# Latent-attention layer on eight cores: order of the key-stage copies and scalings, of the first weight loads, and the path of the rope weights

### What does this kernel compute?

```python
xn = layernorm(x)                                  # x: (2, 4096, 4096) f32
c_q = xn @ w_q_down                                # 4096 -> 1536
q_nope = c_q @ w_q_up_nope                         # 32 heads x 128
q_rope = rope(c_q @ w_q_up_rope)                   # 32 heads x 64
c_kv = xn @ w_kv_down                              # 4096 -> 512, latent keys
k_rope = rope(xn @ w_k_rope)                       # 64, shared by the heads
q_lat = einsum('bhsd,hdr->bhsr', q_nope, wuk)
scores = (q_lat . c_kv + q_rope . k_rope) / sqrt(192), causal
out_lat = softmax(scores) . c_kv
attn = (out_lat . wuv) @ w_out
ffn = 2 * sum over 64 experts of gate * (xn @ A^T) @ B^T      # top 16 of 64, rank 16
y = x + attn + ffn
```

### Which lines change?

There are four parts. In a key step, ScalarE scales the second tile of the next pair (`act_norm` of tile 2t+3) at the head of step t, after the latent copy `act_kv_post` of the step before, instead of at the end of step t-1. GpSimd issues the latent key weights only when x tiles 0 and 1 have landed. The rope weights are cast by eight DMAs from memory to memory (`WQRC`) during groups 3 to 10, and loaded as bf16 by four DMAs of SyncE after the second key stage, where before eight casting DMAs of GpSimd's queue loaded them during the first eight query groups. The rope queries go out through four staging buffers instead of two; the tables `ctab` and `stab` move to other addresses to make room.

```diff
--- before.py
+++ after.py
@@ -59,6 +59,7 @@
     QNS = nc.dram_tensor("qnope_scr", [128, H_, NTOK], BF16, kind="Internal").ap()
     QRS = nc.dram_tensor("qrope_scr", [128, 16, NTOK], BF16, kind="Internal").ap()
     HGS = nc.dram_tensor("hg_scr", [128, 8, NTOK], BF16, kind="Internal").ap()
+    WQRC = nc.dram_tensor("wqr_c", [128, 24576], BF16, kind="Internal").ap()
     ATS = nc.dram_tensor("attn_scr", [128, H_, NTOK], BF16, kind="Internal").ap()
     OUT = nc.dram_tensor("out_own", [NTOK, D_], F32, kind="ExternalOutput").ap()
 
@@ -132,11 +133,11 @@
 
         wqrb = at("wqrb", (128, 24576), BF16, 0)
         qro_tm = [at(f"qro{i}", (128, 2048), BF16, 49152 + 4096 * i) for i in range(2)]
-        tr_stg = [at(f"tr_stg{i}", (128, 512), BF16, 57344 + 1024 * i) for i in range(2)]
-        tba = at("tba", (128, 512), F32, 59392)
-        tbb = at("tbb", (128, 512), F32, 61440)
-        ctab = [at(f"ctab{i}", (128, 64), F32, 63488 + 256 * i) for i in range(2)]
-        stab = [at(f"stab{i}", (128, 64), F32, 64000 + 256 * i) for i in range(2)]
+        tr_stg = [at(f"tr_stg{i}", (128, 512), BF16, 57344 + 1024 * i) for i in range(4)]
+        tba = at("tba", (128, 512), F32, 61440)
+        tbb = at("tbb", (128, 512), F32, 63488)
+        ctab = [at(f"ctab{i}", (128, 64), F32, 133120 + 256 * i) for i in range(2)]
+        stab = [at(f"stab{i}", (128, 64), F32, 133632 + 256 * i) for i in range(2)]
 
         kh = [at(f"kh{i}", (128, 4096), BF16, 8192 * i) for i in range(2)]
         vv = [at(f"vv{i}", (128, 8192), BF16, 16384 + 16384 * i) for i in range(2)]
@@ -180,11 +181,11 @@
         q_out = [sem("q_out0"), sem("q_out1")]
         rt_in, rt_mm = sem("rt_in"), sem("rt_mm")
         rt_tr, rt_v, rt_s, rt_g = sem("rt_tr"), sem("rt_v"), sem("rt_s"), sem("rt_g")
-        wqr_in = sem("wqr_in")
+        wqr_in, castd = sem("wqr_in"), sem("castd")
         rq_mm, rq_v, rq_tr = sem("rq_mm"), sem("rq_v"), sem("rq_tr")
         rq_cv, rq_cs = sem("rq_cv"), sem("rq_cs")
         rq_tab = [sem("rq_tab0"), sem("rq_tab1")]
-        rq_out = [sem("rq_out0"), sem("rq_out1")]
+        rq_out = [sem(f"rq_out{i}") for i in range(4)]
         wkv_in = [sem(f"wkv_in{i}") for i in range(4)]
         kv_mm, kv_e0, kv_e1, kv_kr = sem("kv_mm"), sem("kv_e0"), sem("kv_e1"), sem("kv_kr")
         kv_rope, kv_kb, kv_krd = sem("kv_rope"), sem("kv_kb"), sem("kv_krd")
@@ -494,6 +495,8 @@
         def act_key_step(e, t, lo, hi):
             if t - 1 >= lo:
                 act_kv_post(e, t - 1)
+            if lo <= t and t + 1 < hi:
+                act_norm(e, 2 * t + 3)
             if t + 1 < hi:
                 act_trans_copy(e, 2 * t + 2, 1)
                 act_trans_copy(e, 2 * t + 2, 3)
@@ -504,8 +507,6 @@
             if t + 1 < hi:
                 act_trans_copy(e, 2 * t + 3, 1)
                 act_trans_copy(e, 2 * t + 3, 3)
-            if t + 2 < hi:
-                act_norm(e, 2 * t + 5)
 
 
         def pe_group(e, n):
@@ -647,7 +648,7 @@
         def pe_rope(e, tc, drt):
             k = 4 * tc + drt
             if k == 0:
-                e.wait_ge(wqr_in, 128)
+                e.wait_ge(wqr_in, 64)
                 e.wait_ge(kv_krd, 16)
             if k >= 2:
                 e.wait_ge(rq_v, k - 1)
@@ -692,17 +693,17 @@
             for gi in (0, 2):
                 k = 4 * tc + gi
                 e.wait_ge(rq_tr, k + 1)
-                if k >= 2:
-                    e.wait_ge(rq_out[0], 16 * (k // 2))
-                e.tensor_copy(tr_stg[0][:], bankb(6)[:, 0:512]).then_inc(rq_cv, 1)
+                if tc:
+                    e.wait_ge(rq_out[gi], 16 * tc)
+                e.tensor_copy(tr_stg[gi][:], bankb(6)[:, 0:512]).then_inc(rq_cv, 1)
 
         def act_rope_copy(e, tc):
             for gi in (1, 3):
                 k = 4 * tc + gi
                 e.wait_ge(rq_tr, k + 1)
-                if k >= 2:
-                    e.wait_ge(rq_out[1], 16 * (k // 2))
-                e.copy(tr_stg[1][:], bankb(7)[:, 0:512]).then_inc(rq_cs, 1)
+                if tc:
+                    e.wait_ge(rq_out[gi], 16 * tc)
+                e.copy(tr_stg[gi][:], bankb(7)[:, 0:512]).then_inc(rq_cs, 1)
 
         def sp_rope_tab(e, tc):
             tsl = tc % 2
@@ -719,7 +720,7 @@
                 for gi in range(4):
                     e.wait_ge(rq_cv if gi % 2 == 0 else rq_cs, 2 * tc + gi // 2 + 1)
                     e.dma_start(out=QRS[:, gi * 4:(gi + 1) * 4, tc * 128:(tc + 1) * 128],
-                                in_=view3(tr_stg[gi % 2][:], 128)).then_inc(rq_out[gi % 2], 16)
+                                in_=view3(tr_stg[gi][:], 128)).then_inc(rq_out[gi], 16)
 
 
         def cols(t, K, n):
@@ -1170,6 +1171,8 @@
 
             @blk.gpsimd
             def _(e):
+                for hf in range(2):
+                    e.wait_ge(k_x[1][hf], 16)
                 for q in range(4):
                     e.dma_start(out=wkvcb[:, q * 4608:(q + 1) * 4608],
                                 in_=WKVC[:, 8 * q:8 * q + 8, :].rearrange("p c j -> p (c j)")
@@ -1188,13 +1191,11 @@
                         pool_group_load(e, n + 3)
                     if kind in ("h", "qn"):
                         pool_group_store(e, n)
-                    if N_RAMP <= n < N_RAMP + 8:
-                        j = n - N_RAMP
-                        if j == 0:
-                            e.wait_ge(kv_kr, 16)
-                        e.dma_start(out=wqrb[:, j * 3072:(j + 1) * 3072],
+                    if 3 <= n < 11:
+                        j = n - 3
+                        e.dma_start(out=WQRC[:, j * 3072:(j + 1) * 3072],
                                     in_=WQR[j // 4][:, (j % 4) * 3072:(j % 4 + 1) * 3072]
-                                    ).then_inc(wqr_in, 16)
+                                    ).then_inc(castd, 16)
                 for i in range(2):
                     e.wait_ge(h_out[i], 16 * 4)
                     e.wait_ge(q_out[i], 16 * 16)
@@ -1214,10 +1215,15 @@
                         sp_kv_tab(e, n // 2)
                 e.wait_ge(kv_krd, 16)
                 e.dma_start(out=krp[64:128, :], in_=krodd[:]).then_inc(kd_in, 16)
+                e.wait_ge(kv_kr, 16)
+                e.wait_ge(castd, 128)
+                for j in range(4):
+                    e.dma_start(out=wqrb[:, j * 6144:(j + 1) * 6144],
+                                in_=WQRC[:, j * 6144:(j + 1) * 6144]).then_inc(wqr_in, 16)
                 sp_rope(e)
                 e.wait_ge(kd_in, 16)
-                e.wait_ge(rq_out[0], 16 * 16)
-                e.wait_ge(rq_out[1], 16 * 16)
+                for gi in range(4):
+                    e.wait_ge(rq_out[gi], 16 * 8)
                 stage_end(e, 1)
                 sp_attention(e)
                 stage_end(e, 2)
```

### What did one profiled run look like?

One profiled execution on the slowest core, in us unless ns is written; L12 is line 12 of the kernel. 1 busy time (PEld: TensorE's weight loads), 2 busy tenths in 40 slices (PEclk: granted clock), 3 DMA queues, 4 the chain that ended last, 5 costly groups with the idle time before them and its releaser, 6 DMA issues.

```text
span 3076.5 us, 49521 instructions; the slowest of 8 cores (3062.2 to 3076.5 us)
## 1 busy us (share of the span) xinstructions
PE 2723.7 (89%) x17704; PEld 1491.5 (48%) x17704; DVE 1497.5 (49%) x2883; ACT 1197.1 (39%) x2149; POOL 103.1 (3%) x197
## 2 busy tenths in 40 slices
PE   1899997888978889999999999999999767999999
PEld 1754444777634445554545444545545333444444
DVE  3411015555214448888788778788878700000011
ACT  2400004444200047777777667677767500000000
POOL 0000000000010000000000000000000000000000
PEclk9999998888999999999999999999999888999999
DMA  8324457444273338787787778778767789556552
GB/s 211 107 49 83 76 119 202 159 170 170 45 148 79 73 62 133 138 147 140 136 141 141 131 143 141 142 139 139 139 131 138 141 219 193 131 129 137 124 130 76
DMA packets 706895, 403.81 MB, mean 131 GB/s; under 512 B 646688, under 2 KB 651040, under 8 KB 689632
## 3 DMA queue, kind: packets, MB, share of 16 engines
q1 hardware_dynamic: 681424, 294.73, 42.8%
q0 software_dynamic: 25232, 105.92, 19.5%
HBM read 304.84 MB, written 39.85 MB: 112 GB/s over the span
## 4 chain that ended last, share of the span: by engine, by line
PE 71%; DMA 11%; DVE 8%; issue 5%; DVEq 3%; ACT 1%; SPq 1%; ACTq 0%; another core or an unknown queue 0%; POOLq 0%
PE ps L1018 17%; PE ps L534 13%; PE ps L400 8%; PE ps L822 8%; PE ps L808 6%; DMA probsT<-probs 5%; PE ps L759 5%; DVE nm L861 3%; PE ps L771 3%; PE ps L799 3%; PE ps L655 3%; DMA xbufA<-xown 2%; PE ps L354 2%; PE ps L766 2%; DMA wqn<-wqn 2%
## 5 line engine op out<-in xcount | busy, mean ns | idle before, releaser
L932 ACT ACTIVATE probs<-ps,nm 128x1024 bf16<-128x1024 f32 (+1 forms) x640 | 660.2, 1032 | 375.4 <-DVE nm L861 372.5
L861 DVE TENSOR_REDUCE nm<-ps 128x1 f32<-128x1024 f32 (+1 forms) x640 | 712.7, 1114 | 176.3 <-PE ps L771 170.1
L1018 PE MATMUL ps<-wob,attn_cat 128*128 128x512 bf16 x2048 | 449.3, 382 | 43.4 <-DMA wob<-wout 22.1
L759 PE MATMUL ps<-kh,qn 128*128 128x512 bf16 x1152 | 356.1, 382 | 4.6 <-ACT probs L932 4.6
L1018 PEld LDWEIGHTS ps<-wob,attn_cat 128*128 128x128 bf16 x2048 | 201.3, 98 | 290.0 <-issue 52.1
L1033 DVE TENSOR_TENSOR outb<-ps,xdb 128x512 f32<-128x512 f32 x64 | 44.3, 692 | 558.1 <-PE ps L1018 488.1
L822 PE MATMUL ps<-probsT,vv 128*128 128x256 bf16 (+1 forms) x2560 | 279.0, 265 | 38.0 <-DMA probsT<-probs 38.0
L808 PE MATMUL ps<-wuvb,ckvfm 128*128 128x256 bf16 x2048 | 255.1, 273 | 50.5 <-DVE vv L840 49.7
L896 DVE TENSOR_SCALAR probs<-probs,gsc 128x1024 bf16<-128x1024 bf16 (+1 forms) x640 | 289.7, 453 | 13.2 <-issue 1.3
L822 PEld LDWEIGHTS ps<-probsT,vv 128*128 128x128 bf16 x2560 | 235.6, 99 | 109.8 <-issue 81.1
L799 PE MATMUL ps<-ckvfm,wukb 128*128 128x512 bf16 x1024 | 253.9, 381 | 28.5 <-DVE attnstg L840 19.6
(11 more groups left out here) (104 smaller groups left out, 2033.1 us busy)
## 6 DMA issues: line engine op xcount, KB each, us to landing
xbufC<-xoth SPq DMA_DIRECT2D x48, 1024.0 KB, 10.7
wob<-wout POOLq DMA_DIRECT2D x32, 1024.0 KB, 10.8
xbufA<-xown SPq DMA_DIRECT2D x16, 1024.0 KB, 10.4
xdb<-xown SPq DMA_DIRECT2D x64, 256.0 KB, 8.5
out_own<-outb SPq DMA_DIRECT2D x64, 256.0 KB, 7.8
wbuf<-wqd POOLq DMA_DIRECT2D x12, 1024.0 KB, 9.1
wqn<-wqn POOLq DMA_DIRECT2D x32, 384.0 KB, 7.8
probsT<-probs SPq DMA_TRANSPOSE x640, 3.2
```

The costliest lines, as they stand in the source:

```text
L759: m = e.matmul(pp[:, b * 512:(b + 1) * 512], qn[h % 2][:, qt * 128:(qt + 1) * 128], kh[h % 2][:, (b0 + b) * 512:(b0 + b + 1) * 512], start ...
L861: e.reduce_max(col(nm, K, qt, u), pp, AX, negate=True).then_inc(a_mx, 1)
L932: e.activation(probs[j][:, 0:512 * nb], spair(tick)[:, 0:512 * nb], ACT.Exp, bias=col(nm, K, qt, u), accum_out=col(lg, K, qt, u)).then_inc ...
L1018: m = e.matmul(bank(t), src[:, t * 128:(t + 1) * 128], wob[q % 8][:, i * 512:(i + 1) * 512], start=(c == 0 and i == 0), stop=(c == 4 and i ...
```

### What were the times without the change?

| what | value |
|---|---|
| time, median of 3 runs | 3079.66 us (3078.66 to 3080.41) |
| profiled execution: its time, its span | 3078.13 us, 3076.5 us |
| 0 to 70 us (first loads): TensorE busy, DMA share | 7.46 us of 70, 0.86 |
| 70 to 173 us (first key stage, router): TensorE busy, clock | 89.14 us of 103, 0.93 |
| 173 to 451 us (projection groups): TensorE busy, DMA share | 278.00 us of 278, 0.44 |
| 451 to 821 us (second key stage): TensorE busy, clock | 305.52 us of 370, 0.88 |
| 821 to 875 us (query groups alone): TensorE busy, DMA share | 43.76 us of 54, 0.89 |
| 875 to 1130 us (query groups and rope): TensorE busy, clock | 220.27 us of 255, 0.95 |
| 1130 to 3077 us (attention, output): TensorE busy | 1779.59 us of 1947 |

### What was predicted before the run?

The prediction took TensorE to bound the first 1,130 us wherever it isn't waiting. Its terms, 18 + 6 + 24 + 3 - 1 = 50 us saved, gave 3030 us; it predicted 3028 us, range 2990 to 3050.

### Faster or slower?

New time over old: 0.9756, so faster.

The changed kernel takes 3003.39 us against 3079.16 us of the kernel before in the same runs: a ratio of 0.9756, 95% interval 0.9742 to 0.9769, some 75 us less. The forecast was 3028 us. The profiled execution took 3001.54 us.

A forecast was written before the change was run, and what follows sets the result against it.

The forecast's parts named there:

- the ring behind the wait: Key steps: x load issued after the rope lands 11 us later; the bank-freeing copy waits behind its statistics, TensorE some 4 us early.
- the key-step term: Key steps: the 4.57 us latent-copy wait goes, at most 7 us a step; counted 0.5 us for 13 steps, 6 us.
- moved wait: Key steps: TensorE reaches the transpose bank some 4 us too early, so the wait moves into the step, keeping the clock low.
- the other branch: Key steps: if the moved wait leaves the clock up, another 35 us go.
- 18 us at the start: Start: two x tiles ahead of the weights bring the first scaling some 25 us earlier; last weight quarter then bounds; 18 us saved.
- 24 us for the query weights: Query weights: the 16.6 us of waits for wqn go, with late stores and slow clock around them, 24 us together.
- 3 for the stages: Query groups: four rope staging buffers shorten the stage's end by 3 us; elsewhere those waits are hidden behind TensorE.
- the cast from memory to memory: Rope weights: the cast overlaps groups that leave over half of the transfer time idle; 1 us lost.

### Why was the prediction right in direction and short in size?

The forecast was 3028 us (range 2990 to 3050; its terms add up to 3030), some 50 us less; 3003.39 us were measured, some 75 less.

**The main cause.** The kernel became faster because ScalarE no longer scales a tile while TensorE waits for the latent copy that stood behind that scaling. With this move alone the kernel before took 3021.52 us against 3087.13 on the same chip, ratio 0.9785, where the whole change has 0.9756: 66 of the 75 us. A step of the second key stage fell from 27.3 to some 21.8 us. Over the stage TensorE idles 28.3 us less, and its matmuls, no longer begun at the low clock after each 4.6 us wait, take 28.7 us less (granted clock 0.88 to 0.99).

**Right: the ring behind the wait.** The forecast said that the next bound of a key step is a ring: rope, next x load, statistics, the copy that frees a transpose bank, transposes, rope. The changed trace shows it: in the first 900 us the transposes wait 11 times for that copy, 15.6 us in all. With 1 MB more ahead of each x load the wait grew to 6.75 us in the step examined, the clock fell to 0.89, and steps lasted 26.9 to 29.6 us; the kernel took 3062.81 us, ratio 0.9928, and 53 of the 75 us were gone.

**Wrong: the size of the key-step term.** The forecast took 11 us from issue to landing as fixed, got a moved wait of some 4 us with a low clock behind it, and counted 0.5 us a step, 6 us in all. The key stages gave 63.7 us (6.6 and 57.1). In the changed kernel the even tile's second half landed 8.1 us after the first issue in the step examined, and the moved wait was 0.98 us, behind which sixteen matmuls still took 1.91 us. The 11 us were one core's, read where VectorE waited for the landing for 0.7 to 1.6 us in five of the steps and TensorE not at all: in the kernel before, five of eight cores had medians of 8.4 to 8.7 us and three of 10.3 to 10.7; after, all eight have 8.2 to 8.8. The reasoning from the 11 us was sound: in the run with the extra megabyte the same half landed 11.8 us after x's first issue in the step examined, and the second key stage took 309.3 us against 311.8 before the change. So three to four microseconds of landing decided between 57 us and almost nothing, because the wait counts twice, as idle time and as clock. The forecast did name the other branch, another 35 us if the clock stayed up; that branch came, and 6 and 35 were still 23 us too few.

Why three cores landed later before is not settled; no run took the cores apart. The Trainium skill, HBM Reference, Specifications, says that the two cores of a memory domain share its bandwidth: about 425 GB/s for a core alone, about 358 with both at work. No run here shows which cores met in memory, so whether that made the spread stays open; the neighbours by number of the three slow cores (cores 1, 5 and 6 beside 0, 4 and 7) were among the five quick ones.

**Wrong: 18 us at the start.** The step that failed was that two tiles ahead of the weights would bring the first key matmul forward by 18 us, to some 57 us, with the last weight quarter as its bound. The weights, held back until the two tiles were in, shared the transfer engines with tiles 2 and 3: the last quarter landed at 66.0 us, 9 us behind that, and the last half tile was later still, its statistics starting at 69.26 us instead of 70.65; VectorE's order puts the copy that the first key matmul needs behind them. 1.4 us were saved. With the weights not held back the time is the same (3011.61 us, ratio 0.9753 against 0.9756), and the first key matmul starts at 76.47 us, against 74.79 and 75.31 in the two runs on the same chip that held them back. Both orders move the same bytes through engines that are nearly full (busy share 0.86 over the first 70 us before the change), and need the last of them. The Trainium skill, DMA: Bandwidth & Descriptors, Issuing engines are not separate DMA queues, says that transfers issued by different engines run on the same 16 DMA engines and interleave. The trace agrees: the halves of the third tile landed in 10.1 and 12.2 us when issued with the weights nearly done, and in 17.0 and 26.9 us when issued beside them; those of the fourth in 6.3 and 9.5 us, and in 33.7 and 40.9.

**Half right: 24 us for the query weights and 3 for the stages.** The stretch from the last rope matmul of the keys to attention gave 13.2 us, against 27 in the forecast. With the old way of the rope weights put back it took 274.7 us, against 266.2 and 265.1 in two runs with the new way on the same chip, so this part is worth some 9; the waits for query weights rose to 13.7 us (5.8 with the whole change). The other 4 us stay open. The forecast summed the whole of the waits (16.6 us for query weights, and late stores and a low clock around them); but the bf16 rope weights, 6.3 MB at once, still crowd the first groups: the four loads took a median of 21.5 us, 5.8 us of waits for query weights remain, and one eviction still waited 19.2 us for its store. TensorE's waits for the rope copies stayed at 19.0 us, 8 times, with two staging buffers and with four, and attention began 8.7 us after the last rope transposes in both kernels: the 3 us for a shorter stage end did not come. TensorE waited there for VectorE, whose copies stand behind its rope work, and not for the stores.

**Right: the cast from memory to memory costs nothing.** From the router to the second key stage the kernel took 343.5 us before and 343.1 after; the groups left over half of the transfer time idle.

The direction was right because the wait that the reordering removes was read rightly. That the time fell inside the range was partly luck, since the errors had opposite signs: 58 us too little for the key steps, and some 30 too much for the start, the query weights and the stage end.

### What carries over to other kernels?

When a change removes one wait, time the ring that comes next with durations from all cores, and ask of each whether anything waited for it in the old kernel; a transfer that TensorE didn't wait for shows no tight figure, and here 8.1 or 11.8 us decided between 57 us and almost nothing. Price a TensorE wait of several microseconds at its length plus the slow matmuls behind it, and check whether the wait that replaces it is short enough to keep the clock up. Reordering the loads at the start bought 1 to 2 us here, since the transfer engines were nearly full and the first work needed almost the last byte.

### What did the runs show of the hardware?

In the changed kernel a TensorE wait of 0.98 us in a step left the granted clock up (1.91 us for sixteen matmuls behind it); a wait of 4.57 us in the kernel before and one of 6.75 us with the extra megabyte were followed by sixteen matmuls of 3.57 and 2.96 us. On core 6 of the changed kernel, where the second key stage took 264.2 us, a shorter wait than those, 3.47 us, was followed by slow matmuls too:

```profile
...
538.21 0.81 PE L355 MATMUL ps<-idb,xn_tm 128*128 128x128 bf16 x8 [3.47 <-DVE slabA L368]
538.81 3.41 PE L401 MATMUL ps<-slabA,wkvcb 128*128 128x256 bf16 x16
...
```

The same 1 MB transfers of x, at the same place in the program, landed in a median of 8.4 us on one core and 10.7 us on another in one execution.
